# A decoder layer on one core: entries pooled by diagonal matmuls, and loads and low parts moved in the stage ahead of attention

**Profiler page.** How to read it: one execution, slowest core, us unless ns; L and a number is a source line. 1 busy time by engine, 2 the same in 40 slices (tenths; PEclk the granted TensorE clock), 3 DMA queues, 4 the chain that set the end, 5 groups by cost and what they waited for, 6 DMA issues and landing times. The chain is left out here.

```text
span 936.9 us, 17557 instructions
## 1 busy us (share of the span) xinstructions
PE 837.1 (89%) x5519; PEld 696.5 (74%) x5526; DVE 698.3 (75%) x1564; ACT 459.5 (49%) x1007; POOL 616.9 (66%) x781
## 2 busy tenths in 40 slices
PE   0567999999999999999999999998789988899980
PEld 0346888888888888888888888886675767799970
DVE  4976887888988888878879889886373668555556
ACT  2223545545455455545455554554444556266643
POOL 2558878878778778788787787785061178344432
PEclk9888999999999999999999999999898899999996
DMA  8553021120220220210201202322440012344454
GB/s 310 209 159 84 7 63 36 27 62 0 62 62 0 62 56 6 62 48 14 62 13 49 62 0 62 89 57 95 109 146 0 1 57 80 91 114 126 120 171 138
DMA packets 56939, 69.59 MB, mean 74 GB/s; under 512 B 5686, under 2 KB 51430, under 8 KB 56006
## 3 DMA queue, kind: packets, MB, share of 16 engines
q1 hardware_dynamic: 50342, 58.36, 22.2%
q0 software_dynamic: 3472, 9.35, 2.7%
q10 hardware_dynamic: 3088, 1.40, 0.5%
HBM read 37.61 MB, written 31.50 MB: 74 GB/s over the span
## 5 line engine op out<-in xcount | busy, mean ns | idle before, releaser
L620 PE MATMUL psum<-w_split,x_parts 128*128 128x512 f32 x1152 | 298.8, 404 | 4.6 <-PEq L196 4.4
L620 PEld LDWEIGHTS psum<-w_split,x_parts 128*128 128x128 f32 x1152 | 210.3, 191 | 43.8 <-issue 4.6
L872 POOL TENSOR_TENSOR arena<-arena,rot_s 128x256 f32<-128x256 f32 x128 | 157.7, 1251 | 70.6 <-issue 38.2
L748 ACT ACTIVATE arena<-arena 128x1024 f32<-128x1024 f32 x64 | 67.8, 1060 | 131.9 <-DVE arena L832 131.9
L883 POOL TENSOR_TENSOR stats<-stats 128x8 f32<-128x8 f32 x64 | 123.1, 1923 | 5.0
L887 POOL TENSOR_TENSOR arena<-arena,stats 128x1024 f32<-128x1024 f32 x64 | 122.2, 1910 | 5.0
L648 PE MATMUL psum<-wo,arena 128*128 128x256 f32 x512 | 121.3, 380 | 1.4 <-ACT arena L743 1.4
L728 ACT ACTIVATE arena<-psum 64x128 f32<-64x128 f32 x256 | 69.2, 270 | 68.6 <-PE psum L665 66.3
L648 PEld LDWEIGHTS psum<-wo,arena 128*128 128x128 f32 x512 | 92.3, 190 | 11.7 <-ACT arena L743 1.8
L837 DVE TENSOR_TENSOR arena<-arena,rot_c 128x1024 f32<-128x1024 f32 x64 | 78.4, 1225 | 8.5
L775 DVE TENSOR_REDUCE stats<-arena 128x8 f32<-128x1024 f32 x64 | 77.6, 1212 | 0.0
(11 more groups left out here) (273 smaller groups left out, 1680.8 us busy)
## 6 DMA issues: line engine op xcount, KB each, us to landing
routed_rows<-wds_raw SPq DMA_DIRECT2D x17, 1032.0 KB, 7.2
arena<-routed_rows SPq DMA_DIRECT2D x39, 129.0 KB
arena<-y_rows SPq DMA_DIRECT2D x8, 512.0 KB, 4.6
x<-in_x SPq DMA_DIRECT2D x1, 2048.0 KB, 7.9
arena<-in_Wq SPq DMA_DIRECT2D x1, 2048.0 KB, 15.3
wo<-in_Wo SPq DMA_DIRECT2D x1, 2048.0 KB, 22.8
arena<-in_Wlk SPq DMA_DIRECT2D x1, 2048.0 KB, 27.5
qk_bias<-in_Wlv SPq DMA_DIRECT2D x1, 2048.0 KB, 14.7
```

Source lines behind the costliest of these rows:

```text
L620: last = nc.tensor.matmul(bank[:, :], xs[:, k, :], w_split[:, i, part, k, g * GW:(g + 1) * GW], start=n == 0, stop=n == 5)
L748: nc.scalar.activation(squares, qk_b, ACT.Square).then_inc(squared, 1)
L872: last = nc.gpsimd.tensor_tensor(halves(part[:, i]), halves(src[:, i, :, 0:ROT])[:, :, ::-1, :], mem["rot_s"][:, i, :].rearrange("p (a b) ...
```

**Timings so far.**

- time, median of 3 runs: 940.23 us (938.09 to 945.99)
- profiled execution: 938.81 us
- its span: 936.9 us
- mean granted TensorE clock: 0.968
- busy: TensorE, VectorE, GpSimd, ScalarE: 837.1, 698.3, 616.9, 459.5 us
- TensorE busy from 0 to 60.4 us: 21.16 us
- TensorE busy from 75 to 670 us: 578.79 us

**Reference program.**

```python
# B, S, D = 32, 64, 256; 16 heads of 128; blocks of R = 16 tokens
q  = rope(rmsnorm(x @ Wq  + bq , qn_w))
w  = softmax((x @ Wc + bc).reshape(B, S // 16, 16))
entries = einsum('bcr,bcrh->bch', w, x.reshape(B, S // 16, 16, D))   # 128 entries in all
ck = rope(rmsnorm(entries @ Wk + bk, kn_w)); cv = entries @ Wv + bv
lk = rope(rmsnorm(x @ Wlk + blk, kn_w));     lv = x @ Wlv + blv
# attention over the entries and one sink, and over the local window; merged = mean of both
x = layernorm(x + merged @ Wo + bo)
# then a mixing layer and a feed-forward layer with eight experts, top two
```

**Change tried.** The entries are no longer summed on VectorE and turned: VectorE writes sixteen diagonal matrices, each the identity times the weights of one token place, and TensorE multiplies the tokens with them and sums over the places, which gives the turned entries at once. The raw Wlv now goes where Wq lay, after Wq's low parts are made. The biases are loaded within the stage. GpSimd's three low parts (and all others) are VectorE's; GpSimd splits the first tokens earlier. The loads are issued in another order.

```diff
-    raw = [arena[:, 0:4096], arena[:, 4096:8192], prod]
+    raw = [arena[:, 0:4096], arena[:, 4096:8192], arena[:, 0:4096]]
+    diag = prod[:, 0:BLK * P].rearrange("p (r e) -> p r e", r=BLK)
-    x_t = spare[:, 0:D].rearrange("p (k n) -> p k n", k=KD)
+    x_t = first_ctx(mem)
...
         def _(sp):
-            sp.dma_start(x_blk, a["x"].rearrange("(e r) d -> e r d", r=BLK)).then_inc(loaded_blk, 16)
             sp.dma_start(wc_b, a["Wc"].partition_broadcast(P)).then_inc(loaded_blk, 16)
             sp.dma_start(bc_b, a["bc"].partition_broadcast(P)).then_inc(loaded_blk, 16)
-            sp.dma_start(raw[0].rearrange("p (k n) -> p k n", k=KD),
-                         a["Wq"].rearrange("(k p) n -> p k n", p=P)).then_inc(loaded_raw[0], 16)
+            sp.dma_start(x_blk, a["x"].rearrange("(e r) d -> e r d", r=BLK)).then_inc(loaded_blk, 16)
+            sp.dma_start(x_t, a["xT"].rearrange("(k p) n -> p k n", p=P)[:, :, 0:P]).then_inc(x_loaded, 16)
             sp.dma_start(wo[:, :, :], a["Wo"].rearrange("(h p) n -> p h n", p=P)).then_inc(loaded_wo, 16)
...
+            weights(0, "Wq")
+            weights(1, "Wlk")
+            sp.wait_ge(raw_used, KD)
+            weights(2, "Wlv")
+            sp.wait_ge(entries_done, 1)
+            for g in range(ST):
+                for i, name in enumerate(("bq", "blk")):
+                    sp.dma_start(mem["qk_bias"][:, i, g * GW:(g + 1) * GW],
+                                 a[name][:, g * GW:(g + 1) * GW].partition_broadcast(P)).then_inc(mem["bias_loaded"][min(g, 1)], 16)
...
         def _(pool):
-            pool.wait_ge(split_hi, 2)
-            low(0, 0)
-            low(0, 1)
-            pool.wait_ge(split_hi, 3)
-            low(1, 0)
+            pool.wait_ge(x_loaded, 16)
+            nc.gpsimd.tensor_copy(mem["x_parts"][:, 0], x_t).then_inc(pool_own, 1)
...
-            pool.wait_ge(split_hi, 5)
-            low(2, 0)
...
         def _(dve):
-            link(nc.vector.tensor_tensor(x_blk, x_blk, over(weight, D), ALU.mult))
-            nc.vector.tensor_reduce(entry, cw.rearrange("p (r d) -> p d r", r=BLK), AX_X,
-                                    ALU.add).then_inc(entries_done, 1)
+            dve.wait_ge(ident_loaded, 16)
+            for r in range(BLK):
+                nc.vector.tensor_scalar(diag[:, r, :], ident[:, :], weight[:, r:r + 1], None, ALU.mult).then_inc(diag_ready, 1)
+            for k in range(KD):
+                dve.wait_ge(split_hi, k + 1)
+                low(0, k).then_inc(raw_used, 1)
...
+            for k in range(KD):
+                dve.wait_ge(split_hi, 3 + k)
+                low(1, k)
...
-            dve.wait_ge(split_hi, 6)
-            low(2, 1)
+            for k in range(KD):
+                dve.wait_ge(split_hi, 5 + k)
+                low(2, k)
...
         def _(pe):
             for k in range(KD):
-                last = nc.tensor.transpose(banks[0][:, k * P:(k + 1) * P], entry[:, k * P:(k + 1) * P], ident[:, :])
-            last.then_inc(entry_turned, 1)
+                for r in range(BLK):
+                    if k == 0:
+                        pe.wait_ge(diag_ready, r + 1)
+                    last = nc.tensor.matmul(banks[0][:, k * P:(k + 1) * P], x_blk[:, r, k * P:(k + 1) * P], diag[:, r, :],
+                                            start=r == 0, stop=r == BLK - 1)
+            last.then_inc(entries_done, 1)
```

More of the change, by code:

```diff
@@ L144, in program @@
         mem["raw_loaded"] = ctx.enter_context(nc.semaphore("raw_loaded"))
+        mem["bias_loaded"] = [ctx.enter_context(nc.semaphore(f"bias_loaded{i}")) for i in range(2)]
         with nc.sbuf_tensor("qk_bias", [P, 2, NH * HD], F32) as qk_bias:
@@ L166, in prologue @@
     x_blk = mem["x1_flat"].rearrange("p (t d) -> p t d", t=TILES)
-    entry = late[:, 0:256]
     entryT = late[:, 256:512].rearrange("p (k e) -> p k e", k=KD)
@@ L204, in prologue @@
         loaded_wo, loaded_const = sem("loaded_wo"), sem("loaded_const")
+        ident_loaded = sem("ident_loaded")
         split_hi = sem("split_hi")
         w_logits, w_exp, entries_done = sem("w_logits"), sem("w_exp"), sem("entries_done")
-        entry_turned, entryT_copied = sem("entry_turned"), sem("entryT_copied")
+        diag_ready, entryT_copied = sem("diag_ready"), sem("entryT_copied")
+        raw_used = sem("raw_used")
         ck_raw, cv_raw, cvT_done = sem("ck_raw"), sem("cv_raw"), sem("cvT_done")
@@ L224, in _, with weights @@
         def _(sp):
-            sp.dma_start(x_blk, a["x"].rearrange("(e r) d -> e r d", r=BLK)).then_inc(loaded_blk, 16)
             sp.dma_start(wc_b, a["Wc"].partition_broadcast(P)).then_inc(loaded_blk, 16)
             sp.dma_start(bc_b, a["bc"].partition_broadcast(P)).then_inc(loaded_blk, 16)
-            sp.dma_start(raw[0].rearrange("p (k n) -> p k n", k=KD),
-                         a["Wq"].rearrange("(k p) n -> p k n", p=P)).then_inc(loaded_raw[0], 16)
+            sp.dma_start(x_blk, a["x"].rearrange("(e r) d -> e r d", r=BLK)).then_inc(loaded_blk, 16)
+            sp.dma_start(x_t, a["xT"].rearrange("(k p) n -> p k n", p=P)[:, :, 0:P]).then_inc(x_loaded, 16)
             sp.dma_start(wo[:, :, :], a["Wo"].rearrange("(h p) n -> p h n", p=P)).then_inc(loaded_wo, 16)
[L232 to L240, removed]
+            def weights(i, name):
+                sp.dma_start(raw[i].rearrange("p (k n) -> p k n", k=KD),
+                             a[name].rearrange("(k p) n -> p k n", p=P)).then_inc(loaded_raw[i], 16)
+            weights(0, "Wq")
[7 more added lines that the diff above has]
+                                 a[name][:, g * GW:(g + 1) * GW].partition_broadcast(P)).then_inc(mem["bias_loaded"][min(g, 1)], 16)
             sp.wait_ge(cw_by_act, NH // 8)
@@ L250, in _ @@
             act.dma_start(whT, a["WhT"].rearrange("h e d -> e h d")).then_inc(whT_loaded, 16)
-            for dst, src in ((ident[:, :], a["ident"]), (cos_e, a["cos_entry"]), (sin_e, a["sin_entry"]),
+            act.dma_start(ident[:, :], a["ident"]).then_inc(ident_loaded, 16)
+            for dst, src in ((cos_e, a["cos_entry"]), (sin_e, a["sin_entry"]),
                              (cos_t, a["cos_token"]), (sin_t, a["sin_token"]),
@@ L271, in _ @@
             act.dma_start(mem["wg"][:, :, :], a["wg_w"].rearrange("(k p) n -> p k n", p=P)).then_inc(mem["wg_loaded"], 16)
+            act.wait_ge(w_logits, 1)
+            nc.scalar.activation(weight, logit, ACT.Exp).then_inc(w_exp, 1)
             act.wait_ge(loaded_raw[0], 16)
@@ L274, in _ @@
             high(0, 1)
-            act.wait_ge(w_logits, 1)
-            nc.scalar.activation(weight, logit, ACT.Exp).then_inc(w_exp, 1)
             act.wait_ge(loaded_raw[1], 16)
@@ L280, in _ @@
             high(1, 1)
-            act.wait_ge(entry_turned, 1)
+            act.wait_ge(entries_done, 1)
             nc.scalar.activation(entryT, banks[0][:, 0:KD * P].rearrange("p (k e) -> p k e", k=KD),
@@ L314, in _ @@
             nc.gpsimd.tensor_scalar(sink_l[:, lw - 1::lw], blvT, 0.5, None, ALU.mult).then_inc(sink_l_ready, 1)
-            def low(i, k):
-                src, hi, lo = halves_of(i, k)
-                nc.gpsimd.tensor_tensor(lo, src, hi.bitcast(F32), ALU.subtract)
-            pool.wait_ge(split_hi, 2)
-            low(0, 0)
-            low(0, 1)
-            pool.wait_ge(split_hi, 3)
-            low(1, 0)
+            pool.wait_ge(x_loaded, 16)
+            nc.gpsimd.tensor_copy(mem["x_parts"][:, 0], x_t).then_inc(pool_own, 1)
+            pool.wait_ge(pool_own, 6)
+            nc.gpsimd.tensor_tensor(mem["x_parts"][:, 1], x_t, mem["x_parts"][:, 0].bitcast(F32), ALU.subtract)
             pool.wait_ge(ck_sumsq, 1)
             nc.gpsimd.tensor_scalar(one[1], one[0], 1.0 / HD, RMS_EPS, ALU.mult, ALU.add).then_inc(pool_own, 1)
-            pool.wait_ge(pool_own, 6)
+            pool.wait_ge(pool_own, 7)
             nc.gpsimd.tensor_tensor(one[2], one[1], mem["stats"][:, 0:1], ALU.pow).then_inc(ck_inv, 1)
[L332 to L335, removed]
-            pool.wait_ge(split_hi, 5)
-            low(2, 0)
         @block.vector
@@ L360, in _, with low @@
             link(nc.vector.tensor_scalar(weight, weight, one[5], None, ALU.mult))
-            link(nc.vector.tensor_tensor(x_blk, x_blk, over(weight, D), ALU.mult))
-            nc.vector.tensor_reduce(entry, cw.rearrange("p (r d) -> p d r", r=BLK), AX_X,
-                                    ALU.add).then_inc(entries_done, 1)
-            dve.wait_ge(loaded_const, 16 * 8)
+            dve.wait_ge(ident_loaded, 16)
+            for r in range(BLK):
+                nc.vector.tensor_scalar(diag[:, r, :], ident[:, :], weight[:, r:r + 1], None, ALU.mult).then_inc(diag_ready, 1)
+            def low(i, k):
+                src, hi, lo = halves_of(i, k)
+                return nc.vector.tensor_tensor(lo, src, hi.bitcast(F32), ALU.subtract)
+            for k in range(KD):
+                dve.wait_ge(split_hi, k + 1)
+                low(0, k).then_inc(raw_used, 1)
```

(9 more changed lines are left out.)

**Effect.** Faster: a run takes 1.2% less time than it did.

The kernel after takes 930.92 us (median of 4 runs, 926.71 to 931.76) against 943.11 us for the kernel before (4 runs, 938.09 to 946.32): a ratio of 0.9882, with a 95% interval of 0.9845 to 0.9918. The profiled execution of after took 931.32 us, its span is 929.4 us and its mean granted clock 0.973.

The account below looks back on a forecast made before the run. VectorE was taken to set the end of the stage ahead of attention, TensorE to be nearly always busy afterwards. Attention 9.2 us earlier plus 1 us from early biases gave 10.2 us: about 930 us, range 925.5 to 934.5.

Parts of the forecast that it names:

- the stage's gain reaches the end: From attention's start TensorE is nearly always busy, so whatever the stage ahead gives back should reach the kernel's end.
- Start of attention: End of the first stage: attention starts near 51.2 us instead of 60.44 us, 9.2 us earlier.
- Wo was put near 18 us: Loads of the stage: Wo lands about 18 us, then TensorE does the sinks first, in 9.11 us.
- Wq was put at 25.8 us: Loads of the stage: Wq lands about where Wo did, 25.8 us, and Wlk near 32 us.
- VectorE's first four low parts: In the stage: VectorE takes all six low parts at 2.29 us, busy with these until about 38.9 us.
- the normalisation of the keys: In the stage, after the first four low parts: runs to 43.6 us, with 2.75 us of it on GpSimd.
- Pooling on TensorE: In the stage: VectorE's 8.68 us product and 7.10 us sum become 3.5 us of diagonals; TensorE pools in 8.5 us.
- Early biases: Attention's first step: VectorE's 4.4 us wait goes, but late keys and GpSimd's sink-key wait leave 1 us counted.
- The other side: Rival: Wlv lands ten microseconds late, diagonals' matmuls run at the lower clock, stage end unchanged, 941 us; no separate chance given.

Follow-up runs that it names:

- second trace: The kernel after run once more, unchanged, against the kernel before: 929.68 us (5 runs) against 938.79 us (7 runs), ratio 0.9880 (0.9836 to 0.9923).
- four variants: Before with low parts on VectorE, 932.92 us; after with pooling back on VectorE, 932.87 us, low parts divided with GpSimd, 935.41 us, or biases late, 930.94 us.

**Why the prediction was right in its sum, and where its steps missed.**

**The main cause.** Most of the gain comes from ending the overlap of VectorE and GpSimd. With nothing changed in the kernel before but GpSimd's low parts moved to VectorE, attention started at 55.50 us instead of 60.47 us and the kernel took 932.92 instead of 940.57 us, a ratio of 0.9921 (95% interval 0.9891 to 0.9951), although VectorE then had some 9 us more work; the whole change reached 0.9882 (0.9845 to 0.9918). Before, three groups of VectorE instructions ran long beside GpSimd's: a scaling 3.86 us for 0.23, the product of the pooling 8.68 us for 4.42, two multiplications 4.65 us for 0.28, together 12.3 us, and VectorE waited 2.6 us for others between 23 and 60 us (1.0 us once the low parts were moved). Less four low parts of 2.25 us, this makes 4.9 us where 5.0 us were measured. The other way round, with four low parts given back to GpSimd in the kernel after, attention started 4.2 us later than in the first trace of that kernel (5.4 us later than in its second) and the kernel took 935.41 us, 0.9959 (0.9931 to 0.9987) of the kernel before; VectorE's last low part then took 4.91 us beside GpSimd's, and the load of Wlv was issued 5.7 us later.

**The rule behind it.** The scaling and the two multiplications end within 0.2 us of the end of a GpSimd low part, the product 4.3 us behind the end of one, which is about its own length; and VectorE's sum over the tokens, with one operand, took as long alone (7.21 us) as beside GpSimd (7.10 us). The Trainium skill, page "SBUF — State Buffer", section "SBUF: two separate sides", states that the two engines' shared port pair is "an exclusive lock, not a bandwidth split": whichever starts first, a GpSimd instruction or a VectorE instruction in a two-port mode or with two SBUF inputs (these only against GpSimd reading SBUF), keeps it for the whole instruction. The traces agree: 4.65 us for 0.28, ending 0.15 us after GpSimd's low part.

**Time and direction.** About 930 us and 10.2 us were forecast from a base of 940.23 us; measured were 930.92 us and ratios of 0.9882 and 0.9880, some 11 us. The argument that the stage's gain reaches the end held, within what single traces show: 9.1 us at the first transposes were still 9.7 us at the end of the mixing layer, while in a second trace of the same kernel 9.4 us became 7.4 us, and in four variants the two differed by 1.1 to 3.2 us, either way. That the sum met the median within a microsecond is therefore partly luck.

**Start of attention: 51.2 us forecast, 52.81 and 51.64 us measured.** Three steps missed, and two of them nearly cancelled. Wo was put near 18 us, but the sinks, which wait for it, began only at 22.76 us (22.37 us in the second trace). So the pooling, which TensorE does behind them, ended at 40.0 us and not at 36 us, while the diagonals were ready at 26.8 us. Wq was put at 25.8 us, but ScalarE could begin with it only at 28.22 us, so VectorE's first four low parts ended at 40.75 us and not at 38.9 us. They covered most of the late pooling: VectorE then waited 0.90 us for TensorE's keys and later 0.97 us for its products with Wo. Against this stands the normalisation of the keys. The forecast gave it 2.75 us on GpSimd, read from the kernel before, where 2.17 us of them were one instruction beside a low part of VectorE; without the overlap both GpSimd instructions took 0.77 us, and the whole normalisation 2.7 us instead of 4.7 us. This and the 1.9 us of the late Wq nearly cancel, so that the start came within 1.6 us is partly luck.

**Pooling on TensorE: counted as the first saving, worth less.** The forecast read the product's 8.68 us as the price of pooling; half of it was the overlap. With the product and sum put back into the kernel after (4.42 and 7.28 us for the diagonals' 3.23 us, 8.5 us more work) attention started only 2.9 us later (4.1 us against the second trace) and the kernel took 932.87 us, 0.9919 (0.9890 to 0.9948) of the kernel before, an interval that overlaps that of the whole change. The rest of the 8.5 us is lost behind Wo and the sinks: in all three traces with the pooling on TensorE and every low part on VectorE, attention starts 19.96 to 19.97 us after the sinks end, though the sinks end at 32.84, 31.68 and 31.02 us, so TensorE's order sets the stage there. What pooling ahead of the sinks would give is not shown.

**Early biases: 1 us forecast, nothing visible.** VectorE's wait for them did go, but with the biases loaded late again the kernel took 930.94 us, and its first transposes came at 65.24 us against 65.60 and 65.82 us. VectorE then waits for TensorE's first projections instead, and the distance from attention's start to the transposes moved by 1 us between two traces of one kernel (13.0 and 13.96 us), as the granted clock did. A gain of 1 us is not ruled out, since the intervals of the times are some 3 us to either side. The order of the loads and the new place of Wlv show nothing by themselves either: two kernels that differ in them and in the early biases, both with the pooling on VectorE and no low parts on GpSimd, took 932.92 and 932.87 us. With the pooling on TensorE they were not taken out.

**The other side did not come.** The forecast's rival was that Wlv lands ten microseconds late and that the diagonals' matmuls run at the lower clock. Wlv was issued at 34.69 us and landed by 43.6 us, 3.6 us later than reckoned, and VectorE came to its low parts only at 47.81 us. The matmuls took 7.31 us, with a granted clock of 1.00 of full speed from 34 to 50 us.

**What to carry to other kernels.**

When an instruction takes many times what its size explains, look at what the other of VectorE and GpSimd was doing at its end: here GpSimd's four of six subtractions cost more than they gave, since moving them onto VectorE, the busier engine, made the stage 5.0 us shorter. Work moved to an idle engine pays only as far as that engine can begin it: taking 8.5 us off VectorE gave 2.9 to 4.1 us of the stage, because TensorE had a load to wait for and another sum ahead of it. Before crediting a part of a change, put that part alone into the old kernel and take it alone out of the new one.

**What was not expected of the hardware.**

- The sum of 128x4096 elements along a stride takes 7.21 us on VectorE with GpSimd idle, the same number of elements summed along the row 4.42 us.
- TensorE's granted clock in the first microseconds of attention differed between runs of one kernel: from 53 to 58 us it was 0.69 of full speed in one trace and 0.54 in the other, a mean between its two levels of 1.2 and 2.4 GHz, after 3.75 and 3.10 us without a matmul. The first projections (36 matmuls) took 9.97 and 11.20 us of busy time.
- GpSimd is held up as well as VectorE: its rounding of the first tokens, 0.39 us in the trace before, took 3.78 us in the kernel after, from 13.88 to 17.66 us, beside a VectorE product that ran from 12.98 to 17.40 us.
